# Rounding the last feed-forward's input during the attention before it, and sharing a scale product between two engines

### Which function is being tuned?

```python
def fake_quant_nvfp4(x, global_scale):
    sh = x.shape
    xb = x.reshape(sh[:-1] + (sh[-1] // BLOCK, BLOCK))
    amax = jnp.max(jnp.abs(xb), axis=-1, keepdims=True)
    sc = jnp.clip(amax / FP4_MAX * global_scale, 0.0, FP8_MAX)
    sc8 = sc.astype(jnp.float8_e4m3fn).astype(jnp.float32)
    dq = sc8 / global_scale
    safe_dq = jnp.where(dq == 0.0, 1.0, dq)
    a = jnp.clip(jnp.abs(xb) / safe_dq, 0.0, FP4_MAX)
    q = jnp.sign(xb) * _FP4_VALS[jnp.digitize(a, _FP4_MIDS)]
    return (q * dq).reshape(sh)
```

### Which lines change?

It has five parts.

1. A new class `LastInput` normalises and rounds an input chunk without ACT: a reciprocal root in 16 dependent DVE steps on four numbers per partition (`root`), four normalisations (`normed`) and the block maxima (`peaks`), the block scales (`scales`), the four steps on all numbers (`spread`), POOL's `round`, and the scale product (`finish`). Its block scales lie in SBUF.
2. In the last attention DVE does this for chunks 0 to 2, one part per tile from tile 5 on, between the copy of the heads and the maximum. The twelfth part (`spread` of chunk 2) stands before the last copy of the heads, the last `finish` behind it. POOL rounds after tiles 8 and 12 and at the end. The rounded chunks are kept in four new tiles.
3. The last feed-forward begins with the transposes of chunk 0. Only the last chunk is rounded in its loop: `root` in iteration 0, `normed` and `peaks` in 1, `scales` and `spread` in 2, `finish` in 3.
4. In that loop DVE makes the first 512 columns of each hidden scale product and POOL, behind its rounding, the other 512.
5. In the mix all film products stand ahead of the convolutions. At the experts' end TensorE adds x and the two replies in PSUM (matrix products with the identity, x ahead of the transfers), ACT copies the sum to x, and DVE takes only the moments.

```diff
@@ stage_l1_mix, TensorE
-                film_out(0)
-                film_out(1)
+                for c in range(NC):
+                    film_out(c)
...
                     convolved(b)
-                    if b < 2:
-                        film_out(b + 2)
@@ stage_l1_experts, TensorE
+                    for c in range(NC):
+                        pe.matmul(p_new[c][:], core.ident[:], flat(core.x[:, c * TC:(c + 1) * TC, :]), start=True, stop=False)
+                    for c in range(NC):
+                        pe.wait_ge(replies_loaded[c], 32)
+                        for k in range(2):
+                            last = pe.matmul(p_new[c][:], core.ident[:], flat(replies[:, k, c * TC:(c + 1) * TC, :]), start=False, stop=(k == 1))
+                        last.then_inc(summed, 1)
@@ ScalarE
+                    for c in range(NC):
+                        act.wait_ge(summed, c + 1)
+                        act.copy(core.x[:, c * TC:(c + 1) * TC, :].rearrange("p t d -> p (t d)"), p_new[c][:]).then_inc(x_kept, 1)
@@ VectorE
-                        dve.tensor_tensor(replies[:, 0, at, :], replies[:, 0, at, :], replies[:, 1, at, :], ALU.add).then_inc(summed, 1)
-                        dve.wait_ge(summed, c + 1)
-                        store(dve, c, lambda out: dve.tensor_tensor(out, core.x[:, at, :], replies[:, 0, at, :], ALU.add))
+                        dve.wait_ge(x_kept, c + 1)
+                        for t in range(c * TC, (c + 1) * TC):
+                            last = dve.bn_stats(new_stats[:, t, :], core.x[:, t, :])
...
@@ stage_l3_xattn, GpSimd
+                    if t > TC and t % TC == 0:
+                        ahead.round(pool, t // TC - 2)
+                ahead.round(pool, NC - 2)
@@ VectorE
+                def rounded_input(t):
+                    c, part = divmod(t - TC - 1, TC)
+                    if part == 0:
+                        dve.wait_ge(moved, (c + 1) * TC)
+                        ahead.root(dve, c)
+                    if part == 1:
+                        if c:
+                            ahead.finish(dve, c - 1, xq)
+                        ahead.normed(dve, c)
+                        ahead.peaks(dve, c)
+                    if part == 2:
+                        ahead.scales(dve, c)
+                    if part == 3:
+                        ahead.spread(dve, c)
...
                     if t:
                         heads(t - 1)
+                    if t > TC:
+                        rounded_input(t)
...
+                rounded_input(NT)
                 heads(NT - 1)
+                ahead.finish(dve, NC - 2, xq)
@@ Fp4Blocks
+    def finish_piece(self, eng, m, out, n):
+        k = len(self.pieces)
+        eng.wait_ge(self.rounded, m * k + n + 1)
+        at, nb = self.pieces[n], self.nb // k
+        scale = wide(self.sc8[:, n * nb:(n + 1) * nb].unsqueeze(2), [P, nb, BLOCK])
+        return eng.tensor_tensor(self.blocks(out[:, at]), self.blocks(self.a[:, at]), scale, ALU.mult)
@@ LastInput
+    def root(self, dve, c):
+        st = Steps(dve, self.root_steps, (c - self.first) * self.ROOT)
+        v, y, half = self.v[:], self.y[:], self.half[:]
+        st.done(dve.tensor_scalar(v, self.x.mv[:, c * TC:(c + 1) * TC, 1], EPS, None, ALU.add))
+        st.done(dve.tensor_scalar(half.bitcast(I32), v.bitcast(I32), 1, None, ALU.logical_shift_right))
+        st.done(dve.tensor_scalar(half, half, HALF_EXPONENT, None, ALU.mult))
+        st.done(dve.reciprocal(y, half))
+        for n in range(4):
+            st.done(dve.tensor_tensor(half, y, y, ALU.mult))
+            st.done(dve.scalar_tensor_tensor(half, half, -0.5, v, ALU.mult, ALU.mult))
+            out = self.x.rstd[:, c * TC:(c + 1) * TC] if n == 3 else y
+            st.done(dve.scalar_tensor_tensor(out, half, 1.5, y, ALU.add, ALU.mult))
@@ stage_l3_ffn, TensorE
                 def down(n):
                     c, u = divmod(n, 2)
                     pe.wait_ge(hq_ready, n + 1)
+                    pe.wait_ge(second_ready, n + 1)
@@ ScalarE
-                on_act_rstd(act)
-                normed(0)
-                normed(1)
                 inputs(0)
@@ GpSimd
+                def finish_second(n):
+                    u = n % 2
+                    if n >= 2:
+                        pool.wait_ge(h_turned, n - 1)
+                    fh[u].finish_piece(pool, n // 2, hq[u][:].rearrange("p i k n -> p (i k n)"), 1).then_inc(second_ready, 1)
...
                     fh[u].round(pool, c)
+                    finish_second(n)
+                    if n == 2:
+                        late.round(pool, NC - 1)
@@ VectorE
                 def split_h(n):
                     dve.wait_ge(h_ready, (n + 1) * HALF)
+                    if n >= 2:
+                        dve.wait_ge(second_ready, n - 1)
...
-                    fh[n % 2].finish(dve, n // 2, hq[n % 2][:].rearrange("p i k n -> p (i k n)")).then_inc(hq_ready, 1)
+                    fh[n % 2].finish_piece(dve, n // 2, hq[n % 2][:].rearrange("p i k n -> p (i k n)"), 0).then_inc(hq_ready, 1)
...
-                on_dve_rstd(dve)
-                norm.on_vector(dve)
-                split_x(0)
-                split_x(1)
-                finish_x(0)
                 product(0)
...
                     split_h(n)
-                    if u == 0 and c + 1 < NC:
-                        finish_x(c + 1)
+                    if n == 0:
+                        late.root(dve, NC - 1)
+                    if n == 1:
+                        late.normed(dve, NC - 1)
+                        late.peaks(dve, NC - 1)
                     if n:
                         finish_h(n - 1)
-                    if u == 0 and c + 2 < NC:
-                        split_x(c + 2)
+                    if n == 2:
+                        late.scales(dve, NC - 1)
+                        late.spread(dve, NC - 1)
+                    if n == 3:
+                        late.finish(dve, NC - 1, xq)
```

More of the change, by code:

```diff
@@ L3346, in stage_l3_ffn @@
+HALF_EXPONENT = 2.0 ** 63.5
+def stage_l3_ffn(core, out_dram, written, xq):
     nc = core.nc
@@ L3558, in build_program @@
         stage_l2_ffn(core)
-        stage_l3_xattn(core)
-        stage_l3_ffn(core, out, written)
+        xq = [core.sb(f"l3_xq{c}", [P, CH], BF16) for c in range(NC)]
+        stage_l3_xattn(core, xq)
+        stage_l3_ffn(core, out, written, xq)
 def slabs(W, k):
```

115 lines of the change are left out of this document (74 added, 41 removed).

### What does the profiler show before the change?

How to read it: one execution, slowest core, us unless ns; L and a number is a source line. 1 busy time by engine, 2 the same in 40 slices (tenths; PEclk the granted TensorE clock), 3 DMA queues, 4 the chain that set the end, 5 groups by cost and what they waited for, 6 DMA issues and landing times. The chain is left out here.

```text
span 1129.5 us, 21570 instructions
## 1 busy us (share of the span) xinstructions
PE 744.5 (66%) x7859; PEld 549.2 (49%) x7859; DVE 746.6 (66%) x2335; ACT 410.4 (36%) x789; POOL 377.2 (33%) x470
## 2 busy tenths in 40 slices
PE   4887587566667866462899156449799999922322
PEld 2555344345445844431898045225687878611111
DVE  4898488699992346555787655665365656459985
ACT  3788522333322053321232322325344444332221
POOL 3563899233333040065344000010021212114544
PEclk9999799555556679555999658659799999965555
DMA  8400000011000050013543200000000000000000
GB/s 307 180 2 2 0 1 1 19 54 55 28 2 1 2 93 1 1 68 91 183 152 125 82 1 1 0 1 0 1 2 3 3 2 2 2 1 0 10 9 19
DMA packets 23418, 42.54 MB, mean 38 GB/s; under 512 B 2658, under 2 KB 13507, under 8 KB 22580
## 3 DMA queue, kind: packets, MB, share of 16 engines
q1 hardware_dynamic: 21044, 36.50, 9.7%
q0 software_dynamic: 2272, 4.69, 1.3%
HBM read 22.56 MB, written 8.40 MB: 27 GB/s over the span
## 5 line engine op out<-in xcount | busy, mean ns | idle before, releaser
L3040 POOL TENSOR_TENSOR l3x_probs<-l3x_E,l3x_inv 128x1024 f32<-128x1024 f32 x16 | 30.9, 1932 | 103.4 <-DVE l3x_inv L3079 103.4
L362 ACT ACT_TABLE_LOAD x9 | 11.5, 1283 | 140.9 <-PEq L151 140.9
L3065 DVE TENSOR_REDUCE l3x_top<-l3x_p_s 128x8 f32<-128x512 f32 x32 | 20.6, 687 | 59.5 <-PE l3x_p_s L2911 59.5
L2054 POOL DMA_INDIRECT moe_replies<-l1gb_inbox x39 | 37.9, 972 | 56.7 <-DVE l1gb_inbox L2189 51.8
L2143 ACT ACTIVATE l1gb_hidden<-l1gb_hidden 128x512 f32<-128x512 f32 x39 | 24.6, 630 | 75.0 <-DVE l1gb_hidden L2175 70.5
L2100 PE MATMUL l1gb_p_h<-l1gb_xT,l1gb_w_now 128*128 128x128 f32 x312 | 44.6, 288 | 6.6 <-issue 4.6
L680 POOL TENSOR_TENSOR l0x_kspread<-l0x_kT,l0x_groupmask 128x512 f32<-128x512 f32 x32 | 32.7, 1042 | 40.9 <-ACT l0x_kT L604 40.8
L963 PE MATMUL l0f_p_h<-l0f_hpad,l0f_taps 128*128 128x512 f32 x96 | 43.2, 596 | 3.4 <-DVE l0f_hpad L1025 3.4
L3402 PE MATMUL l3fb_p_h<-identity_bf,l3fb_hq 128*128 128x128 bf16 x64 | 8.3, 311 | 55.6 <-DVE l3fb_hq L3340 55.6
L2100 PEld LDWEIGHTS l1gb_p_h<-l1gb_xT,l1gb_w_now 128*128 128x128 f32 x312 | 39.5, 198 | 10.6 <-issue 8.8
L2109 PE MATMUL l1gb_p_y<-params_l1w,l1gb_hidden 128*128 x312 | 41.1, 275 | 0.8 <-ACT l1gb_hidden L2143 0.8
(11 more groups left out here) (657 smaller groups left out, 2409.8 us busy)
## 6 DMA issues: line engine op xcount, KB each, us to landing
l1gb_w_now<-params_l1w SPq DMA_DIRECT2D x39, 256.0 KB, 2.5
params_l1w<-in_l1w SPq DMA_DIRECT2D x2, 2048.0 KB, 12.0
l_toeplitz<-s4d_lags SPq DMA_DIRECT2D x64, 64.0 KB
moe_slots<-l1f_blank SPq DMA_DIRECT2D x1, 2535.0 KB, 16.1
l1gb_inbox<-moe_slots SPq DMA_DIRECT2D x9, 260.0 KB, 5.3
params_l3x<-in_l3x SPq DMA_DIRECT2D x1, 2048.0 KB, 22.3
l1g_rows<-moe_replies SPq DMA_DIRECT2D x8, 256.0 KB, 5.1
params_l2x<-in_l2x SPq DMA_DIRECT2D x1, 1028.5 KB, 16.0
```

The costliest lines, as they stand in the source:

```text
L2054: pool.indirect_dma_start(moe.replies[:, :], bass.IndirectOffsetOnAxis(inbox[:, j, D:D + 1].bitcast(I32), 0), outbox[:, j, :], None).then_ ...
L3040: pool.tensor_tensor(Pn[:], E[:], wide(inv[:].rearrange("p a j -> p j a").unsqueeze(3), [P, J, 2, S]), ALU.mult)\
```

### How long did it take before?

| | us |
|---|---|
| median of 3 runs | 1134.46 (1131.89 to 1135.89) |
| the profiled execution | 1131.25 |
| its span in the trace | 1129.5 |
| DVE busy in the span | 746.6 (66%) |
| PE busy | 744.5 (66%) |
| ACT busy | 410.4 (36%) |
| POOL busy | 377.2 (33%) |

### What happened to the run time?

Run time went down by 1.5%.

The changed kernel takes 1117.41 us, the median of four runs (1113.81 to 1118.58). Four runs of the kernel before beside it gave 1131.89 to 1135.89, with a median of 1134.7. The ratio is 0.9846, with an interval of 0.9821 to 0.987. The forecast was 1119.

What follows compares the result with a forecast made beforehand. The last feed-forward was taken as a serial front and a VectorE-bound loop. Front -14.2, loop +6.5, film -3.6 and experts' end -1.8 sum to -13.1 from 1131.25: 1118, stated as 1119 us, range 1110 to 1126.

Steps and rivals of the forecast that it cites:

- Front: Last feed-forward's start: serial chain goes, -16.0 us from attention's end to first product, -14.2 with the attention's +1.8.
- Attention: Last attention: inserted work mostly fits VectorE's idle time before the scores' maximum; it ends 1.8 us later.
- The overrun of the roots: Attention: POOL's late probabilities make a root overrun by 0.5 us; 1.0 taken for the two together, bounds 0 and 4.
- Its own sign of being wrong: Attention: the prediction is wrong if tiles grow by over a microsecond.
- Loop with conflicts: Last feed-forward's loop: inserted VectorE steps wait for POOL, costing 15.5 us over iterations 0 to 3.
- Present excess: Last feed-forward's loop: existing waits of L3321 and L3325 beside POOL mostly go, 4.5 us saved.
- Loop without conflicts: Last feed-forward's loop: work removed less work added, -5.6 us, of which -4.5 was taken.
- Film: Convolution stage: two film products moved up run at a higher clock, -3.6 us, bounds 0 and -3.8.
- Experts' end: Experts' end: TensorE sums and ACT copies, leaving VectorE only moments, -1.8 us, bounds -2.4 and +5.
- The conflicts were not cheap: Rival, chance 0.20: VectorE's small steps slip between POOL's operations; loop +0.5 or -4.5 us, total 1112 or 1107.
- the upstream edits: Rival, chance 0.09: film and experts' end changes give nothing, loop conflicts at their upper end, +9 us; total 1126.
- the gap in the attention: Rival, chance 0.05: VectorE's inserted work in the attention lies on the path, 31 us for three chunks; total 1149.

Runs made afterwards that it cites:

- the run with PSUM: Changed kernel with the last chunk's peaks, powers and least values in PSUM instead of SBUF; 1118.81 us, ratio 0.987 to the kernel before.

### Why was the prediction right?

**Front.** Right: -16.2 against -16.0 between the attention's end and the first product, by the steps named.

**Attention.** Forecast +1.8, measured +3.0. The last spread cost +0.54, from the last tile but one's output to the last copy of the heads (3.52, not 2.98); 0.8 was forecast, though its own rows give 2.05 - 1.37 = 0.7. The tiles cost +0.69 where 1.0 was forecast, but that is near by luck. The overrun of the roots behind POOL's late probabilities was there (the first step of the second and third root took 0.56, not 0.16) and cost nothing, since 0.3 of idle time stayed behind those roots. Of the 0.69, 0.17 lies in the first tile, ahead of any insert, and some 0.06 in each of nine later ones, whose cause was not found. The idle time that remained, 35.9, was forecast as 31: ten of the twelve parts stand before a maximum, and a root takes 3.1, not 3.5. What failed is that TensorE's matmuls were taken to last as before: the lower clock in the last tile added 1.7, and no step of the prediction asked for the clock there. Its own sign of being wrong, tiles that grow by over a microsecond, came true for this one tile.

**Loop with conflicts.** The mechanism was right in each iteration, and each price close. Costs against the same steps alone: the root 7.8 and not 3.1, so +4.7 (forecast 5.1); normalisations and half product 2.9 + 0.25 = 3.1 (4.2; the first of the four normalisations got ahead of POOL and took 0.34); scales 6.7 and not 1.9, so +4.8 (5); last chunk's scale product 1.1 (1.2). That is 13.7 against 15.5. The disputed point, whether one-input steps of a few elements wait, is settled by the rows: L3421 and L3422 over four elements took 1.25 and 1.19. Here the Trainium skill's rule (page "SBUF — State Buffer", section "Who interferes with whom"), which the prediction set beside the trace, agrees with it: such steps wait too, and a reduction, which it excepts, ran through beside POOL in 0.69 with both its tensors in SBUF (1027.74).

**Present excess.** Forecast -4.5. L3321 lost 1.8 in sum (eight at a mean of 607 before, 387 after), L3325 1.9 (929 and 693); one whole scale product of 2283 ns, which was not in the forecast, adds 1.07. That makes -4.8. But the reason given holds only in part. L3325's waits stay away in every version of the changed loop. L3321's went because the inserted steps took them, and they are back where the inserts leave the loop (mean 598 with all small work in front).

**Loop without conflicts.** What remains of the measured +3.5 is 3.5 - 13.7 + 4.8 = -5.4, forecast -4.5: root and normalisations take 3.1 and 1.1 and not 3.5 and 1.3, and I had rounded the sum down. The last scale product was no shorter, as said: from POOL's last subtraction to the kernel's last output it is 5.9 (1107.86 to 1113.74), against 5.7. So the loop's miss of 3.0 is made of three terms, each of which came out better than forecast: conflicts 1.8, present excess 0.3, and 0.9 of the loop without conflicts, which is known only as the remainder.

**Film.** -4.0 against -3.6. The four film products take 9.04 in place of some 12.8, which is the bound of -3.8 for the two moved ones; the convolutions, taken as unchanged, give the rest.

**Experts' end.** Forecast -1.8, +0.1 in the one profile, about -1.5 over thirteen. The term was nearly right, as far as two profiles of the old order can tell. What varies is when the replies come and at which clock TensorE's first sum runs: I had taken full clock, and it took 1.98 to 1.99 in six of the eleven profiles, 2.5 to 3.8 in the others.

**The total.** The mechanisms carried the forecast, but that the sum came so close is luck, as the terms' misses cancel: the loop 3.0 better, the attention 1.2 and the experts' end 1.9 worse, film 0.4 better, the front's last step 0.2. The sum was 1118 for a profiled execution that took 1118.58; stages that the diff does not touch were 1.0 longer in it.

None of the rivals came about. The conflicts were not cheap (that half of L3321's eight lie below their median spoke for nothing, as half always do), the upstream edits give some 5.5 together, the gap in the attention was free but for 0.7 at most over its tiles.

### What carries over to other kernels?

A small step that works in SBUF alone is not cheap where it stands beside POOL: its price is what is left of POOL's running operation, whatever its own size (a reciprocal and reductions did not pay it). So when work is inserted into a loop, look for the stretch in which POOL is idle, or for a step with an operand in PSUM, and put it there; moving the very same steps a few microseconds was worth 7 us here, and the whole placement 18. And a stage's own time from several profiles tells more than a total, which unchanged stages move by a few microseconds.

### What did the hardware show that I had not expected?

- Here one POOL operation held up at most one VectorE step: five operations held up five steps of the root, four held up four (1.25, 1.19, 0.97, 1.18 without POOL's half product). Steps between them ran through when they read or wrote PSUM (0.19 for L3370 in the run with PSUM), when they were reductions (0.69 at 1027.74) and, in the root, at the reciprocal (0.18). Taking the wait off four steps by PSUM gave 1.6 in all, because the next SBUF steps took most of the waits.
- The granted clock over the same 42 matmuls of the attention's last tile was 0.69, 0.53 and 1.00 in versions that differ only in VectorE's small steps, and against the kernel before in POOL's rounding, in the same stage. It repeats from run to run of one version, also where the stage starts several microseconds earlier or later (8 profiles at 20.7 to 20.8 from the last maximum to the last output, none between), so it goes with the program, not with chance. Its cause was not found.
